# Cross-attention stage: probabilities turned as float16 by TensorE, their second parts by DMA, projections moved to the end of a unit

### Which function is being tuned?

```python
comp = jax.nn.relu(initial @ W1 + b1) @ W2 + b2
comp = comp.reshape(B, POOL_OUT, CTX_LEN // POOL_OUT, D).mean(axis=2)
remaining_out = _cross_attn(remaining, comp, Wq, Wk, Wv, Wo)
initial_out = _causal_self_attn(initial, Wq, Wk, Wv, Wo)
...
x = _layernorm(x + _L0_attn_ref(x, ...), axis=-1)
x = _layernorm(x + _L0_ffn_ref(x, ...), axis=-1)   # top-1 of 8 experts
x = _layernorm(x + _L1_attn_ref(x, L1_attn_R), axis=-1)
x = _layernorm(x + _L1_ffn_ref(x, ...), axis=-1)
```

### What was edited?

The rounding of the probabilities is moved ahead of the turning. ScalarE writes `ph` (float16) from `prob`, TensorE turns the eight blocks of `ph` with a float16 identity into one PSUM bank, and ScalarE copies them to `pth`. VectorE makes `pl` = `prob` - `ph` in SBUF, and a transposing DMA on the queue of SyncE makes `ptl`. `ph`, `pl`, `pth`, `ptl` have two buffers each. Turning is now done for unit n+1 in pass n, after its exponential in the same pass; maxima of unit n+2 are turned in pass n. Projections of coming inputs go to the end of a pass, behind the matmuls with values. Routing steps lag one or two passes more, with three buffers for the output rows. The values' matmuls take all `pth` blocks first, then all `ptl` blocks.

```diff
 SyncE:
+                for u in range(UNITS):
+                    loads_till(u - 1)
+                    need(sp, pv_ready, u - 1)
+                    sp.wait_ge(pl_done, u + 1)
+                    sp.dma_start(ptl[u % 2][:, :, :], pl[u % 2][:, :], transpose=True).then_inc(ptl_in[u % 2], 16)
 ScalarE:
-                    if u < UNITS:
-                        act.wait_ge(mt_ready, u + 1)
-                        act.activation(mts[u % 2][:, :], MT, ACT.Copy, scale=-1.0).then_inc(mts_done, 1)
-                    if 0 <= n < UNITS:
-                        for i in range(2):
-                            act.wait_ge(t_ready, 2 * n + i + 1)
-                            act.activation(pth[:, 512 * i:512 * i + 512], ps_t[i][:, :], ACT.Copy).then_inc(pth_done, 1)
+                    if job_at(n - 1):
+                        high_job(*job_at(n - 1))
+                    u = n + 1
+                    if 0 <= u < UNITS:
                         act.wait_ge(sh_ready, u + 1)
+                        need(act, pl_done, u - 1)
                         act.activation(prob[u % 2][:, :], ps_s[u % 2][:, :], ACT.Exp, scale=float(HD) ** -0.5).then_inc(exp_done, 1)
+                        need(act, t_ready, u - 1)
+                        act.wait_ge(exp_done, u + 1)
+                        act.activation(ph[u % 2][:, :], prob[u % 2][:, :], ACT.Copy).then_inc(ph_done, 1)
+                        need(act, pv_ready, u - 1)
+                        act.wait_ge(t_ready, u + 1)
+                        act.activation(pth[u % 2][:, :, :].rearrange("p j q -> p (j q)"), PT, ACT.Copy).then_inc(pth_done, 1)
...
+                    u = n + 2
+                    if u < UNITS:
+                        act.wait_ge(mt_ready, u + 1)
+                        act.activation(mts[u % 2][:, :], MT, ACT.Copy, scale=-1.0).then_inc(mts_done, 1)
 TensorE (after the shift of unit n+1, the scores of n+2 and the output projection):
+                    if 0 <= u < UNITS:
+                        projected(*job_ahead(n))
+                        pe.wait_ge(ph_done, u + 1)
+                        need(pe, pth_done, u)
+                        for j in range(8):
+                            ins = pe.transpose(PT[:, P * j:P * j + P], ph[u % 2][:, P * j:P * j + P], c["ident_16"][:, :])
+                        ins.then_inc(t_ready, 1)
+                    turn_rows(n)
...
+                        pe.wait_ge(max_done, u + 1)
+                        pe.transpose(MT, mx[u % 2][:, :], c["ident"][:, :]).then_inc(mt_ready, 1)
 (then the matmuls with the values of unit n)
+                    if job_at(n):
+                        pe.wait_ge(pth_done, min(n + 2, UNITS))
+                        project(*job_at(n))
 VectorE (start of a pass: rests of turned rows, of the last projection, attended tile n-1; then maxima, residual):
-                            dve.wait_ge(pth_done, 2 * n + i + 1)
-                            dve.tensor_tensor(ptl[:, 512 * i:512 * i + 512], ps_t[i][:, :], pth[:, 512 * i:512 * i + 512], SUB
-                                              ).then_inc(ptl_done, 1)
+                        dve.wait_ge(ph_done, u + 1)
+                        need(dve, ptl_in[u % 2], 16 * (u // 2))
+                        dve.tensor_tensor(pl[u % 2][:, :], prob[u % 2][:, :], ph[u % 2][:, :], SUB).then_inc(pl_done, 1)
```

More of the change, by code:

```diff
@@ L189, in turned_counts, with turned_till, job_ahead @@
     return counts
+def turned_till(n):
+    return sum(bool(turned_pieces(i)) for i in range(n))
+def job_ahead(n):
+    for i in range(n - 1, -1, -1):
+        if job_at(i):
+            return job_at(i)
+    return "keys", 0, 0
 def layer0_attention(nc, dr, c, raw_w2, raw_got):
@@ L221, in layer0_attention @@
         prob = [sb(f"prob{i}", [P, 1024], F32) for i in range(2)]
-        pth, ptl = sb("pth", [P, 1024], F16), sb("ptl", [P, 1024], F16)
+        ph, pl = ([sb(f"{name}{i}", [P, 1024], F16) for i in range(2)] for name in ("ph", "pl"))
+        pth, ptl = ([sb(f"{name}{i}", [P, 8, P], F16) for i in range(2)] for name in ("pth", "ptl"))
         rs = sb("rs", [P, HEADS], F32)
@@ L231, in layer0_attention @@
         rstd = [sb(f"rstd{i}", [P, 1], F32) for i in range(2)]
-        rows = [sb(f"out{i}", [P, 4, ROW], F32) for i in range(2)]
+        rows = [sb(f"out{i}", [P, 4, ROW], F32) for i in range(3)]
         lga, lg = sb("lga", [P, 4, EXPERTS], F32), sb("lg", [P, 4, EXPERTS], F32)
@@ L239, in layer0_attention @@
         pf, pf2 = sb("pf", [P, 4, EXPERTS], F32), sb("pf2", [P, 4, EXPERTS], F32)
-        pos = [sb(f"pos{i}", [P, 4], I32) for i in range(2)]
+        pos = [sb(f"pos{i}", [P, 4], I32) for i in range(3)]
         ps_s = [ctx.enter_context(nc.psum_tensor(f"a_ps_s{i}", [P, 1024], F32)) for i in range(2)]
@@ L245, in layer0_attention @@
         ps_m = ctx.enter_context(nc.psum_tensor("a_ps_m", [P, 512], F32))
+        PT = ps_t[1][:, :].bitcast(F16)
         OUT = ps_o[:, 0:HEADS * VW]
@@ L262, in sig @@
             return nc.alloc_semaphore("a_" + name)
-        xt_in, rows_got, scattered = ([sig(f"{name}{i}") for i in range(2)] for name in ("xt_in", "rows_got", "scattered"))
+        xt_in, rows_got = ([sig(f"{name}{i}") for i in range(2)] for name in ("xt_in", "rows_got"))
+        scattered = [sig(f"scattered{i}") for i in range(3)]
         xh_done, xl_done = sig("xh_done"), sig("xl_done")
@@ L275, in layer0_attention @@
             sig(n) for n in ("s_ready", "max_done", "mt_ready", "mts_done", "sh_ready", "exp_done"))
-        t_ready, pth_done, ptl_done = sig("t_ready"), sig("pth_done"), sig("ptl_done")
+        ph_done, pl_done, t_ready, pth_done = (sig(n) for n in ("ph_done", "pl_done", "t_ready", "pth_done"))
+        ptl_in = [sig(f"ptl_in{i}") for i in range(2)]
         pv_ready, rs_done, o_done = sig("pv_ready"), sig("rs_done"), sig("o_done")
@@ L318, in weights_load, with loads_till @@
                                  dr["mw2"][e:e + 1, :, :].rearrange("e (c p) n -> p (e c) n", p=P)).then_inc(raw_got, 16)
-                loads = [(BU * b + 2 * k - 7 if k > 1 else BU * b - 13 + 2 * k, block_load, BLOCKS * b + k) for b in range(B) for k in range(BLOCKS)]
+                split_slot = {split_at(n): n for n in range(UNITS)}
+                loads = [(split_slot.get(K - 2, -1 - BLOCKS + K) + 1, block_load, K) for K in range(B * BLOCKS)]
                 loads += [(unit_of(4 * (G - 2) + 3) + 3 if G > 1 else -4, rows_load, G) for G in range(B * GROUPS)]
                 loads += [(9 * i + 4, weights_load, i) for i in range(EXPERTS)]
-                for _, load, i in sorted(loads, key=lambda entry: entry[0]):
-                    load(i)
+                loads.sort(key=lambda entry: entry[0])
+                def loads_till(n):
+                    while loads and loads[0][0] < n:
+                        _, load, i = loads.pop(0)
+                        load(i)
+                for u in range(UNITS):
[3 more added lines that the diff above has]
+                    sp.dma_start(ptl[u % 2][:, :, :], pl[u % 2][:, :], transpose=True).then_inc(ptl_in[u % 2], 16)
+                loads_till(2 * UNITS)
             @block.gpsimd
@@ L333, in _ @@
                 split_x(1)
-                for n in range(0, UNITS + 6):
+                for n in range(0, UNITS + 8):
                     job = job_at(n - 1)
@@ L352, in _ @@
                         if t % 4 == 0:
-                            need(pool, scattered[g % 2], 64 * (g // 2))
-                            pool.tensor_copy(rows[g % 2][:, :, D + 1:D + 2].rearrange("p j a -> p (j a)"), c["ids"][:, 4 * g:4 * g + 4]
+                            need(pool, scattered[g % 3], 64 * (g // 3))
+                            pool.tensor_copy(rows[g % 3][:, :, D + 1:D + 2].rearrange("p j a -> p (j a)"), c["ids"][:, 4 * g:4 * g + 4]
                                              ).then_inc(ids_done, 1)
@@ L358, in _ @@
                         pool.nop(nofuse=True)
-                        pool.tensor_scalar(rows[g % 2][:, t % 4, 0:D], r[t % 2][:, :], mv[t % 2][:, 0:1], rstd[t % 2][:, :], SUB, MUL
+                        pool.tensor_scalar(rows[g % 3][:, t % 4, 0:D], r[t % 2][:, :], mv[t % 2][:, 0:1], rstd[t % 2][:, :], SUB, MUL
                                            ).then_inc(x1_done, 1)
@@ L363, in _ @@
                         split_x(K)
-                    g = group_done(n, 6)
+                    g = group_done(n, 8)
                     if g is not None:
@@ L373, in _ @@
                                 out=dr["routed"][:, :],
-                                out_offset=bass.IndirectOffsetOnAxis(ap=pos[g % 2][:, j:j + 1], axis=0),
-                                in_=rows[g % 2][:, j, :], in_offset=None).then_inc(scattered[g % 2], 16)
-                for i in range(2):
-                    pool.wait_ge(scattered[i], 64 * (B * GROUPS // 2))
+                                out_offset=bass.IndirectOffsetOnAxis(ap=pos[g % 3][:, j:j + 1], axis=0),
```

(180 more changed lines are left out.)

3 lines of the change are left out of this document (removed).

### What did one profiled run look like?

One profiled execution on the slowest core, in us unless ns is written; L12 is line 12 of the kernel. 1 busy time (PEld: TensorE's weight loads), 2 busy tenths in 40 slices (PEclk: granted clock), 3 DMA queues, 4 the chain that ended last, 5 costly groups with the idle time before them and its releaser, 6 DMA issues. The chain is left out here.

```text
span 1749.6 us, 36918 instructions
## 1 busy us (share of the span) xinstructions
PE 1566.7 (90%) x14226; PEld 1401.4 (80%) x14226; DVE 1223.7 (70%) x2519; ACT 914.7 (52%) x1610; POOL 528.5 (30%) x681
## 2 busy tenths in 40 slices
PE   3999999999981899999599998999989999899995
PEld 3888888888871899999488887888878888788874
DVE  3688888888883888888446566666566665766655
ACT  3555555555542666665355545555455554555533
POOL 0154545445453444444211112211122111211121
PEclk8899999999995899999699999999999999999997
DMA  3121222122112655552223241223412325122330
GB/s 109 32 71 36 74 68 60 48 66 74 56 38 79 218 166 158 168 167 83 64 40 66 55 92 40 57 60 59 89 40 54 63 56 92 40 47 46 61 74 24
DMA packets 207562, 130.88 MB, mean 75 GB/s; under 512 B 152222, under 2 KB 195871, under 8 KB 207264
## 3 DMA queue, kind: packets, MB, share of 16 engines
q1 hardware_dynamic: 197984, 103.27, 24.4%
q0 software_dynamic: 9408, 25.27, 4.0%
HBM read 65.21 MB, written 29.44 MB: 54 GB/s over the span
## 5 line engine op out<-in xcount | busy, mean ns | idle before, releaser
L1736 ACT ACTIVATE c_prob<-c_ps_s,c_nmax 128x128 f32<-128x128 f32 (+7 forms) x64 | 74.5, 1164 | 201.4 <-DVE c_nmax L2005 201.3
L2081 DVE TENSOR_TENSOR c_hl<-c_sq,c_hh 128x512 fp32r<-128x512 f32 x128 | 88.3, 690 | 78.9 <-ACT c_hh L1776 78.9
L1863 PE MATMUL c_ps_o<-c_vh,c_pth 128*128 128x256 f16 x544 | 123.4, 275 | 16.3 <-issue 10.7
L1864 PE MATMUL c_ps_o<-c_vl,c_pth 128*128 128x256 f16 x544 | 122.9, 273 | 0.0
L90 PE MATMUL c_ps_s<-c_xh,c_eh 128*128 128x512 f32 (+3 forms) x320 | 120.4, 376 | 2.8 <-DVE c_el L2021 1.5
L2005 DVE TENSOR_REDUCE c_nmax<-c_ps_s 128x1 f32<-128x128 f32 (+7 forms) x64 | 81.9, 1287 | 55.2 <-PE c_ps_s L1853 55.2
L1683 POOL TENSOR_TENSOR c_ve<-c_mv,g_eps 128x1 f32<-128x1 f32 x64 | 27.4, 428 | 296.8 <-DVE c_mv L2075 296.8
L92 PE MATMUL c_ps_s<-c_xh,c_el 128*128 128x512 f32 (+3 forms) x320 | 116.6, 364 | 0.0
L1916 PE MATMUL c_ps_t<-c_th,l_fcT 128*128 128x512 f32 x256 | 103.6, 405 | 14.4 <-ACT c_th L1758 14.4
L91 PE MATMUL c_ps_s<-c_xl,c_eh 128*128 128x512 f32 (+3 forms) x320 | 116.0, 363 | 0.0
L867 DVE TENSOR_TENSOR a_ptl<-a_ps_t,a_pth 128x512 f16<-128x512 f32 x160 | 102.9, 684 | 18.1 <-ACT a_pth L471 17.5
(11 more groups left out here) (347 smaller groups left out, 5987.7 us busy)
## 6 DMA issues: line engine op xcount, KB each, us to landing
b_w<-in_mw1b_dram SPq DMA_DIRECT2D x39, 514.0 KB
b_xin<-routed SPq DMA_DIRECT2D x39, 258.0 KB, 3.1
a_raw<-in_xT_dram SPq DMA_DIRECT2D x32, 256.0 KB, 3.0
a_rows<-in_x_dram SPq DMA_DIRECT2D x16, 512.0 KB, 4.2
c_x<-x SPq DMA_DIRECT2D x16, 512.0 KB, 4.1
out_dram<-c_r POOLq DMA_DIRECT2D x16, 512.0 KB, 3.4
raw_w<-in_mw_dram SPq DMA_DIRECT2D x8, 512.0 KB, 5.2
routed<-t_pad SPq DMA_DIRECT2D x9, 258.0 KB, 2.8
```

The source lines that it names most:

```text
L1863: pe.matmul(out, pth[u % 2][:, at + t, :], vh[:, t, :], start=t == 0, stop=False)
L1864: pe.matmul(out, pth[u % 2][:, at + t, :], vl[:, t, :], start=False, stop=False)
```

### How fast was the old version?

| What | Value |
|---|---|
| Median of 3 runs (lowest, highest) | 1746.68 us (1745.16, 1750.88) |
| Profiled execution, and its span | 1751.6 us, 1749.6 us |
| PE / DVE / ACT / POOL busy, whole span | 90% / 70% / 52% / 30% |
| 150 to 350 us (33 to 34 units): PE / DVE / ACT busy | 192.4 / 168.8 / 111.9 us, granted clock 1.00 |
| 350 to 560 us: the same | 170.5 / 161.6 / 101.9 us, granted clock 0.92 |
| First and last turning of maxima (L675) | 34.7 us, 512.2 us |
| Two subtractions of a unit (L867) at 255.07 us | 1.28 us |
| The same subtraction of 1024 columns from SBUF in a later stage (L1997) | 1223 ns |
| Transposing DMAs of that stage, issue to landing | 3.0 and 3.1 us |
| Six matmuls of an output projection, loads from 250.41 us; next group's load | 251.12 us |
| 40 matmuls of probabilities and values | 251.60 to 252.60 us |

### Faster or slower?

New time over old: 1.0324, so slower.

| | Before | After |
|---|---|---|
| Median | 1748.03 us | 1803.91 us (1803.43 to 1810.94, 4 runs) |
| Ratio of the runs, 95% interval | | 1.0324 (1.0299 to 1.035) |
| Span of the profiled execution | 1749.6 us | 1801.4 us |
| First and last turning of maxima | 34.7, 512.2 us | 34.6, 561.6 us |
| First and last gather of rows into the second stage | 594.1, 835.2 us | 645.8, 886.9 us |

(The kernel before ran four times here, 1745.16 to 1750.88 us. On the chip of the experiments it ran thirteen times, with a median of 1749.49 us.) The change makes the kernel 56 us slower by the medians, and 51.8 us by the spans of the two profiled executions. In these the whole loss is in the first stage: the loop of 80 units takes 49.5 us more (561.6 - 34.6 against 512.2 - 34.7), the second stage begins 51.7 us later and lasts 241.1 us in both.

The account below looks back on a forecast made before the run. The prediction took TensorE to bound the first stage before, and the series chain to make it idle after: 0.57 us a unit, 46 us over 80 units, lowered to 0.35 us, 28 us, giving 1775 us, range 1748 to 1802.

Parts of the forecast that it names:

- the direction: Whole kernel: forecast slower, 1775 us; chance of slower by over 0.3% 0.76, within 0.3% 0.07, faster 0.17.
- What limits the stage: First stage: TensorE sets the pace, with hardly a gap in a unit without a projection, 4.14 us.
- The chain: First stage: shift, exponential, rounding, turning in series; turning at 2.8 us, TensorE idle about 1.0 us, unit 5.15 instead of 4.14.
- What TensorE saves: First-stage transpositions: eight at half the bytes take 0.45 us instead of 0.84, saving 0.4 us a unit.
- The transposing DMAs: First stage: they land 3 us after issue, with a unit's time to spare, and cost nothing.
- the size of the loss per unit: First stage, 80 units: 0.57 us more a unit, 46 us, then taken as 0.35 us a unit, 28 us.
- The reduction: From 0.57 to 0.35 us a unit: sequence-start units have more scores to fill the gap, and earlier waits fall away.
- both sums: First-stage pair of units, one with and one without a projection: 10.6 us before, 11.75 us after.
- The term that was missing: First stage: the forecast added engine times and idle time and named no change of TensorE's granted clock.
- The other side: First stage: TensorE finds enough work beside exponential and rounding; only its saved 0.4 us a unit counts, 32 us, about 1715 us.

### Why the direction was right and the size wrong

**The main cause.** The change puts a tile's shift, exponential, rounding and turning into one pass in series. TensorE stood 65.6 us in all before the turning, waiting for ScalarE's rounded probabilities, and its granted clock, 1.00 before, was about 0.9. With the float16 tile made straight by an exponential, one pass of 1.06 us earlier in each of 80 units and with the same number of ScalarE passes, the kernel took 1749.3 us against 1803.9 for the changed one and 1749.5 before: the wait was 5.8 us, the clock 0.96 to 0.99 and the loss was gone. The change also moved the projections of coming inputs behind the matmuls with values, where they no longer fill this wait; putting them back alone was not tried, so how much of the wait that move opened is not known.

**What limits the stage.** The prediction said that TensorE sets the pace before the change. The trace bears it out: 192.4 of 200 us busy from 150 to 350 us, at full clock. What delays TensorE there comes straight into the time.

**The chain.** It put the time from shift to turning at 2.8 us and a unit without a projection at 5.15 us. At a granted clock of 1.00 the trace shows 2.97 and 5.48 us, and 7.05 us for a unit with a projection, which was put at about 6.6. ScalarE's three passes of 1024 columns took 1.03, 1.06 and 1.02 us. The Trainium skill, "ScalarE: Activation LUTs", section "What ACT_TABLE_LOAD costs", gives 186 ns and 0.833 ns an element for a pass with immediate scale and bias, which by estimate is 1.04 us for 1024 columns; the trace agrees, with 1.02 to 1.06 us.

**What TensorE saves.** Eight float16 turnings were put at 0.45 us, 0.4 less than in float32. They took 0.45 us (405.21 to 405.66). This saving is real but goes into the wait. Even with the chain shortened it did not make the kernel faster than before (ratio 1.0002). In the profiled execution of that kernel the loop took 7.1 us less than before (470.3 against 477.4 us), not 32. TensorE then waited 15.6 us for VectorE's residual sum and 6.1 us for the transposing DMA, and its clock was 0.96 to 0.99; that these took the rest of the saving is likely from the sizes, and was not tested by itself.

**The transposing DMAs.** They were said to cost nothing. Without 78 of the 80 the kernel took 1804.8 us against 1803.9, the same. Once the chain was a pass shorter, TensorE did wait for them, 6.1 us in 7 waits.

**The step that failed: the size of the loss per unit.** The prediction worked out 0.57 us a unit, 46 us in all, and then lowered it to 0.35 us, 28 us in all, on the guess that the units at a sequence's start would fill the gap and that earlier waits would fall away. The loop shows (561.6 - 34.6 - 512.2 + 34.7) / 79 = 0.63 us a unit. The reduction had no row behind it. Even in the fourth sequence, where the granted clock after was 0.92 and then 1.00, the 20 units took 9.7 us longer, 0.49 us a unit. The 0.57 us itself came near partly by luck. It is half the difference of a pair of units of 10.6 us before, among the shortest of the trace, and one of 11.75 us after; a later pair at a clock of 1.00 took 11.55 us before (349.33 to 360.88) and 12.53 us after (389.30 to 401.83). Against this pair both sums were too short, by 0.9 and 0.8 us, so the misses nearly cancel and leave 0.49 us a unit.

**The term that was missing: the clock.** All the terms were added at full clock. The granted clock was 0.93, 0.89 and 0.92 in three stretches from 60 to 510 us, against 1.00 before. The same first ten units of a sequence, 59.1 to 59.2 us before, took 69.8 us at a clock of 0.83, 71.0 us at 0.78 and 65.1 us at 0.92. So the lower clock of the second and third sequence alone cost 4.7 and 5.9 us, 10.6 us of the 49.5; what the clock cost in the other two is not separated. Eight added matmuls in each of TensorE's waits brought the clock to 1.00, 0.97 and 0.97 and the time from 1803.9 to 1788.5 us, but a part of this came by another way: at a clock of 1.00 in both, the turning began 0.08 us after the rounding ended instead of 0.25, and a unit took 5.32 us instead of 5.48. The Trainium skill, "TensorE: Matmul & The Clock Gate", section "A second HAM failure mode: psum-queue depth-cycling", tells of a kernel whose TensorE idles briefly and often between groups of matmuls: it goes back and forth between its two clocks and loses throughput. If that holds here too, the time comes out higher than a sum at full clock; the trace agrees, with waits of at most 1.8 us before the turning and matmuls 0.22 us apart instead of 0.11 in some stretches.

**The other side.** That only TensorE's saved 0.4 us a unit would count, for about 1715 us, did not come true in any of the runs. Moving the turning one pass later, which takes the rounding off TensorE's path, gave 1774.4 us: TensorE then waited for the copy of the turned tile (13.2 us) and for VectorE's maxima and residual (24.7 us), at a clock of 0.93 to 0.96.

### What carries over to other kernels?

When a step moves to another engine or another pass, write down the whole chain between two uses of the bottleneck engine, and compare it with the work that this engine has meanwhile; the difference is lost in every iteration, however little work was added. A saving on the bottleneck engine counts only after that. If the gap is there, look at TensorE's granted clock as well: here it fell from 1.00 to about 0.9, and no sum at full clock had that. And first look for a way to give the waiting consumer its operand by an instruction that reads the source itself (here a second exponential), and make the other form afterwards.

### What did the runs show of the hardware that was not expected?

- TensorE's clock fell to 1.2 GHz in stretches in which it was 88% busy (177.0 of 200 us), with no wait for ScalarE before the turning above 1.8 us: the granted clock was 0.89 from 150 to 350 us. With added matmuls in these waits it was 0.97.
- The same ten units took 65.1, 69.8 and 71.0 us at granted clocks of 0.92, 0.83 and 0.78.
- Added work on TensorE, eight matmuls in each pass, made the kernel 15 us faster. The instruction behind the wait began 0.08 us after its operand was written when TensorE was busy until then, and 0.25 us after it when TensorE had stood idle.
- An exponential from PSUM straight to float16 took 1.02 us for 1024 columns, no more than the copy that it replaced (1.06 us).
- The transposing DMAs of 256 KB each kept their 3.1 us from issue to landing (median) in this stage, and taking 78 of them out changed nothing (1804.8 against 1803.9 us), though the DMA share fell from 0.41 to 0.18.
